# Attention and feed-forward in one kernel: all 32 heads in one sequence, score operands as half-precision high and low parts

## What was changed

All 32 heads run in one sequence with one opening. The opening holds the norm and transposes of the first sequence, q and k of head 0, 16 values (the first eight heads' half) and two blocks of maxima. The other 48 values, the chunks of head 1, and the second sequence's transposes become side items of steps: four values in each of heads 1 to 4 and 17 to 20, eight transposes in head 14, 16 values in head 15. The split value weights go to DRAM and are read back for that. A value now costs two ScalarE copies and one GpSimd subtraction; its bias is added in the feed-forward half instead. The norm is taken for two groups at a time and applied on ScalarE. q and k are scaled by 16 and staged as float16 high and low parts; scores and maximum tiles read the same float16 tiles, and the separate half-precision copy goes. The core of the diff:

```diff
+QK_SCALE = 16.0
+ROW_SCALE = 32768.0
...
+CHUNKS_OF_ONE = (1, 5, 9, 13)
+LATE_VALUES_AT = (5, 11)
+EARLY_VALUES_AT = (1, 3, 5, 9, 11, 13, 17, 19, 21, 25, 27, 29, 33, 37, 43, 45)
...
+    def side_work(g):
+        work = {}
+        if g == 0:
+            for c, t in enumerate(CHUNKS_OF_ONE):
+                work[t] = ("chunk", 1, c)
+        if g + 2 < HEADS:
+            for c in range(NB):
+                work[(NB // 2 + c // 2) * KT + CHUNKS_AT[c % 2]] = ("chunk", g + 2, c)
+        first = g % H - 1
+        if 0 <= first < KT // 4:
+            for k in range(4):
+                work[k // 2 * KT + LATE_VALUES_AT[k % 2]] = ("value", value_number(g // H, 1, first * 4 + k), 0)
+        if g == H - 2:
+            for k in range(TURNS):
+                work[1 + 4 * k] = ("turn", k // DT, k % DT)
+        if g == H - 1:
+            for tt, t in enumerate(EARLY_VALUES_AT):
+                work[t] = ("value", value_number(1, 0, tt), 0)
+        return work
...
+    def opening_items():
+        order = []
+        for pair in range(NB // 2):
+            groups = range(2 * pair, 2 * pair + 2)
+            order += [("turn", gr, c) for gr in groups for c in range(DT)]
+            order += [("chunk", 0, gr) for gr in groups]
+        maxima = iter([(blk, kt) for blk in range(2) for kt in range(KT)])
+        for tt in range(KT):
+            order.append(("value", tt, 0))
+            order += [("max", *next(maxima)) for _ in range(2)]
+        side = ring = 0
+        for kind, a, b in order:
+            if kind in ("chunk", "max"):
+                yield kind, a, b, side
+                side += 1
+            else:
+                yield kind, a, b, ring
+                ring += 1
...
-        qA = [sb(f"q_hilo{u}", [P, S], F32R) for u in range(2)]
-        kA = [sb(f"k_hihi{u}", [P, S], F32R) for u in range(2)]
-        qB = [sb(f"q_hi_max{u}", [K + 1, S], F32R) for u in range(2)]
-        kB = [sb(f"k_lo_one{u}", [K + 1, S], F32R) for u in range(2)]
-        qM = [sb(f"q_half{u}", [K + 1, S], F16) for u in range(2)]
-        kM = [sb(f"k_half{u}", [K + 1, S], F16) for u in range(2)]
-        half_st = sb("half_st", [P, S], F16)
+        qA = [sb(f"q_hilo{u}", [P, S], F16) for u in range(2)]
+        kA = [sb(f"k_hihi{u}", [P, S], F16) for u in range(2)]
+        qB = [sb(f"q_hi_max{u}", [K + 1, S], F16) for u in range(2)]
+        kB = [sb(f"k_lo_one{u}", [K + 1, S], F16) for u in range(2)]
+        hi_st = sb("hi_st", [P, S], F16)
+        lo_st = sb("lo_st", [P, S], F16)
         qk_new = sb("qk_new", [P, BLK], F32)
-        lo_st = sb("lo_st", [P, S], F32)
+        wv_first = [sb(f"wv_first{k}", [P, S], F32R) for k in range(2)]
...
+            def fill_high(g, cols, full):
+                u = g % 2
+                for dst, src in ((qA[u][0:K, cols], hi_st[0:K, cols]), (kA[u][0:K, cols], hi_st[K:P, cols]),
+                                 (kA[u][K:P, cols], hi_st[K:P, cols]), (qA[u][K:P, cols], lo_st[0:K, cols])):
+                    sp.dma_start(dst, src).then_inc(full, 16)
+            def fill_low(g):
+                u = g % 2
+                for dst, src in ((qB[u][0:K], hi_st[0:K]), (kB[u][0:K], lo_st[K:P])):
+                    sp.dma_start(dst, src).then_inc(low_full, 16)
...
+            def low_value(n):
+                pool.wait_ge(vh_ready, n + 1)
+                nc.gpsimd.tensor_tensor(v_new[:, n % 4, :, K + 1:VW], v_wide[:, :].rearrange("p (h k) -> p h k", k=K),
+                                        v_new[:, n % 4, :, 0:K], ALU.subtract).then_inc(v_ready, 1)
...
+                nc.scalar.activation(qk_new[:, :], ps_aux[:, n % SIDE], ACT.Identity, bias=b_cur[:, 0:1],
+                                     scale=QK_SCALE)\
                     .then_inc(qk_ready, 1)
...
+            def take_value(n, bank):
+                if n:
+                    act.wait_ge(v_ready, n)
+                act.wait_ge(v_kept[n % 4], n // 4 * 16 + 16)
+                nc.scalar.activation(v_wide[:, :], bank, ACT.Copy, scale=V_SCALE)
+                nc.scalar.activation(v_new[:, n % 4, :, 0:K], bank.rearrange("p (h k) -> p h k", k=K), ACT.Copy,
+                                     scale=V_SCALE).then_inc(vh_ready, 1)
...
+                    act.wait_ge(s_full, g * STEPS + t + 1)
+                    act.wait_ge(pv_done, g * STEPS + t + 1)
+                    nc.scalar.activation(p_f[:, r], ps_score[:, bank], ACT.Exp, scale=exp_scale)
+                    nc.scalar.activation(p_h[:, r], ps_score[:, bank], ACT.Exp, scale=exp_scale).then_inc(exp_done, 1)
+                    for kind, a, c, n in items[t - TAKE_LAG] if t >= TAKE_LAG else ():
+                        if kind == "chunk":
+                            take_chunk(a, c, n)
+                        else:
+                            act.wait_ge(aux_full, n + 1)
+                            if kind == "value":
+                                take_value(a, ps_aux[:, n % SIDE])
+                            else:
+                                take_turned(a, c, ps_aux[:, n % SIDE])
+                    tile = scale_tile_at(g, t)
...
-                nc.vector.tensor_copy(hi_w[:, cols], qk_new[:, :]).then_inc(hi_ready, 1)
-                nc.vector.tensor_copy(half_st[:, cols], qk_new[:, :]).then_inc(half_ready, 1)
...
+                nc.vector.tensor_copy(hi_st[:, cols], qk_new[:, :]).then_inc(hi_ready, 1)
...
-                q = qM[u][:, blk * BLK:(blk + 1) * BLK].rearrange("k (p t) -> k t p", t=TB)[:, tt]
-                nc.tensor.matmul(ps_aux[:, bank], q, kM[u][:, ch * BLK:(ch + 1) * BLK],
...
+                q = qA[u][:, blk * BLK:(blk + 1) * BLK].rearrange("k (p t) -> k t p", t=TB)[:, tt]
+                nc.tensor.matmul(ps_aux[:, n % SIDE], q, kA[u][:, ch * BLK:(ch + 1) * BLK],
...
+            def value(n, high, low, bank, full):
+                half, tt = divmod(n, KT)
+                toks, cols = slice(tt * P, (tt + 1) * P), slice(half % 2 * BLK, (half % 2 + 1) * BLK)
+                parts = [(t, w, ct) for ct in range(DT) for t, w in ((xTh, high), (xTh, low), (xTl, high))]
+                for m, (t, w, ct) in enumerate(parts):
+                    mm = nc.tensor.matmul(bank, t[:, ct, toks], w[:, ct, cols],
+                                          start=(m == 0), stop=(m == len(parts) - 1))
+                mm.then_inc(full, 1)
...
+            def head(g, u, maxima, items):
                 for t in range(STEPS):
-                    j, kt = divmod(t, KT)
                     for k in range(2) if t % 2 == 0 else ():
-                        for ahead, blk, of, number in maxima[t + k]:
-                            max_tile((u + ahead) % 2, g + u + ahead, blk, of, (g + u) * STEPS + 2 * KT + t + k,
-                                     (side0 + number) % SIDE)
-                    for gr, c, number in turns[t]:
-                        if c == 0:
-                            pe.wait_ge(ln_step, ((b + 1) * NB + gr + 1) * NORM)
-                        pe.wait_ge(*used.pop(0))
-                        used.append((x_split, b * TURNS + gr * DT + c + 1))
-                        for k in range(TB):
-                            mm = nc.tensor.transpose(ps_aux[:, (side0 + number) % SIDE, k * P:(k + 1) * P],
-                                                     x_all[:, gr, k, c * P:(c + 1) * P], ident[:, :])
-                        mm.then_inc(aux_full, 1)
+                        for to, blk, of, n in maxima[t + k]:
+                            max_tile(to, blk, of, n)
                     if t + AHEAD < STEPS:
-                        score(u, g + u, t + AHEAD)
-                    elif not (last and u == 1):
-                        score(1 - u, g + u + 1, t + AHEAD - STEPS)
+                        score(g, t + AHEAD)
+                    elif g + 1 < HEADS:
+                        score(g + 1, t + AHEAD - STEPS)
+                    for kind, a, c, n in items[t]:
+                        if kind == "chunk":
+                            if a == H and c == 0:
+                                pe.wait_ge(x_split, 2 * TURNS)
+                            project(a, c, n)
+                        if kind == "turn":
+                            if c == 0:
+                                pe.wait_ge(ln_done, NB + a + 1)
+                            pe.wait_ge(*used.pop(0))
+                            used.append((x_split, TURNS + a * DT + c + 1))
+                            turn_x(a, c, ps_aux[:, n % SIDE], aux_full)
+                        if kind == "value":
+                            if a == KT or a == 2 * KT:
+                                pe.wait_ge(wv_back, a // KT * 32)
+                            pe.wait_ge(*used.pop(0))
+                            used.append((vh_ready, a + 1))
+                            value(a, wvh_again, wvl_again, ps_aux[:, n % SIDE], aux_full)
                     if t % 2:
-                        for chunk, number in chunks[t]:
```

(260 more changed lines are left out.)

459 lines of the change are left out of this document (180 added, 279 removed).

## The program it belongs to

```python
def _L0_attn_ref(x, Wq, bq, Wk, bk, Wv, bv, Wo, bo, gamma, beta):
    q = jnp.einsum('bsd,dhk->bshk', x, Wq) + bq      # k and v alike
    scores = jnp.einsum('bqhk,bshk->bhqs', q, k) * scale      # scale = 1 / sqrt(64)
    attn = jax.nn.softmax(scores, axis=-1)
    ctx = jnp.einsum('bhqs,bshk->bqhk', attn, v)
    y = x + jnp.einsum('bqhk,hkd->bqd', ctx, Wo) + bo
    ...                                               # layer norm with gamma and beta
x = x + _layernorm(_L0_attn_ref(_layernorm(x), ...))
x = x + _layernorm(_L0_ffn_ref(_layernorm(x), ...))   # silu(x wg) * (x wu), then wd; hidden width 768
```

## Where the time went without the edit

| what | value |
|---|---|
| profiled execution, its own time | 3000.37 us |
| its span | 2998.6 us |
| granted TensorE clock, mean | 0.979 |
| busy, share of span: PE / DVE / ACT / POOL | 95% / 81% / 83% / 78% |
| stretch 600 to 1200 us (heads): PE / DVE / ACT / POOL busy | 600.00 / 526.79 / 557.44 / 543.55 us |
| one exponential on ScalarE, p_f / p_h | 607 / 610 ns (x2048 each) |
| one low part on GpSimd, p_l | 1302 ns (x1536) |
| one maximum on VectorE | 682 ns (x2048) |

### Its profile

How to read it: one execution, slowest core, us unless ns; L and a number is a source line. 1 busy time by engine, 2 the same in 40 slices (tenths; PEclk the granted TensorE clock), 3 DMA queues, 4 the chain that set the end, 5 groups by cost and what they waited for, 6 DMA issues and landing times. The chain is left out here.

```text
span 2998.6 us, 82490 instructions
## 1 busy us (share of the span) xinstructions
PE 2849.2 (95%) x33632; PEld 2195.3 (73%) x33632; DVE 2421.0 (81%) x4409; ACT 2494.4 (83%) x4763; POOL 2347.6 (78%) x2026
## 2 busy tenths in 40 slices
PE   5799999999999999969999999999999999789997
PEld 4577777777777777756777777777777777567775
DVE  5688888888888888867888888888888888456664
ACT  3599999999999999947999999999999999646554
POOL 4599999999999999936999999999999999314334
PEclk9899999999999999979999999999999999899998
DMA  2623333333333334015233333333333332212110
GB/s 96 163 54 68 73 71 69 67 67 67 67 68 71 69 71 99 17 52 174 55 70 70 70 70 71 70 68 67 67 67 67 71 68 68 84 70 85 43 50 22
DMA packets 211660, 214.06 MB, mean 71 GB/s; under 512 B 158672, under 2 KB 181328, under 8 KB 198992
## 3 DMA queue, kind: packets, MB, share of 16 engines
q1 hardware_dynamic: 211280, 208.79, 29.5%
HBM read 53.16 MB, written 37.88 MB: 30 GB/s over the span
## 5 line engine op out<-in xcount | busy, mean ns | idle before, releaser
L490 POOL TENSOR_TENSOR p_l<-p_f,p_h 128x512 f16<-128x512 f32 x1536 | 1958.1, 1302 | 125.1 <-ACT p_h L556 119.6
L603 DVE TENSOR_REDUCE mx<-ps_aux 128x1 f32<-128x512 f32 x2048 | 1355.7, 682 | 275.8 <-PE ps_aux L769 255.1
L555 ACT ACTIVATE p_f<-ps_score 128x512 f32<-128x512 f32 x2048 | 1240.5, 607 | 60.4 <-PE ps_score L782 4.5
L556 ACT ACTIVATE p_h<-ps_score 128x512 f16<-128x512 f32 x2048 | 1247.7, 610 | 0.0
L806 PEld LDWEIGHTS ps_ctx<-v_hi_one_lo,p_h 128*128 128x128 f16 x16384 | 810.8, 98 | 283.8 <-issue 168.0
L781 PE MATMUL ps_score<-q_hilo,k_hihi 128*128 128x512 f32 x2048 | 1008.4, 492 | 1.9 <-ACT p_h L556 1.9
L806 PE MATMUL ps_ctx<-v_hi_one_lo,p_h 128*128 128x65 f16 (+1 forms) x16384 | 934.6, 195 | 0.8 <-POOL p_l L490 0.8
L782 PE MATMUL ps_score<-q_hi_max,k_lo_one 65*128 65x512 f32 x2048 | 814.9, 398 | 0.0
L806 PE MATMUL ps_ctx<-v_hi_one_lo,p_l 128*128 128x65 f16 x8192 | 793.3, 193 | 0.0
L769 PE MATMUL ps_aux<-k_half,q_half 65*128 65x512 f16 x2048 | 617.9, 382 | 15.8 <-DVE mx L603 15.5
L806 PEld LDWEIGHTS ps_ctx<-v_hi_one_lo,p_l 128*128 128x128 f16 x8192 | 531.7, 98 | 0.0
(11 more groups left out here) (131 smaller groups left out, 2511.6 us busy)
## 6 DMA issues: line engine op xcount, KB each, us to landing
k_hihi<-hi_st SPq DMA_DIRECT2D x64, 512.0 KB, 8.8
v_heads<-v_new SPq DMA_DIRECT2D x64, 258.0 KB, 2.0
v_hi_one_lo<-v_heads SPq DMA_DIRECT2D x32, 516.0 KB, 9.5
q_hilo<-hi_st SPq DMA_DIRECT2D x32, 512.0 KB, 4.4
q_hilo<-lo_st SPq DMA_DIRECT2D x32, 512.0 KB, 6.7
q_hi_max<-hi_st SPq DMA_DIRECT2D x32, 512.0 KB, 4.7
k_lo_one<-lo_st SPq DMA_DIRECT2D x32, 512.0 KB, 7.1
heads<-ctx_n SPq DMA_DIRECT2D x128, 128.0 KB, 2.0
```

Source lines behind the costliest of these rows:

```text
L490: nc.gpsimd.tensor_tensor(p_l[:, r], p_f[:, r], p_h[:, r], ALU.subtract).then_inc(lo_pool, 1)
L555: nc.scalar.activation(p_f[:, r], ps_score[:, bank], ACT.Exp, scale=K ** -0.5)
L556: nc.scalar.activation(p_h[:, r], ps_score[:, bank], ACT.Exp, scale=K ** -0.5).then_inc(exp_done, 1)
L603: nc.vector.reduce_max(mx[:, blk % 2, tt, ch:ch + 1], ps_aux[:, bank], AX_X).then_inc(max_read, 1)
```

## A guess before measuring

The prediction took TensorE to set the pace inside the heads. From 3000 us it took 80, 104 and 50 off and added 88, giving 2854, stated as 2850 us, with a range of 2795 to 2905 us.

## Measured

The kernel now needs 3.5% less time.

The changed kernel takes 2893.89 us (median of four runs, 2893.77 to 2896.84); the kernel before took 3000.10 us beside it. The ratio is 0.9647, 95% interval 0.9631 to 0.9664: 3.5% faster, inside the forecast range and 44 us above the forecast time.

The account below looks back on a forecast made before the run.

Parts of the forecast that it names:

- Float16 scores: In the heads, float16 score matmuls save an estimated 0.04 us a step, about 80 us over 2048 steps.
- The prologue between the sequences: Between the sequences, a gap without exponentials (about 1322 to 1410 us) and some 16 us of head stretch go: about 104 us.
- The opening: Before the heads, ending at about 133 us, it loses 16 values, one head's chunks and some norm work: about 50 us.
- Products moved into the heads: 48 values, some 12 chunks and eight transposes move into the heads, giving back about 88 us of TensorE at 1.38 us each.
- the wait that the forecast expected there: In head 15, with 16 values, ScalarE's two copies a value were to make it wait somewhat; no size given.
- The second sequence's norm: Norm and transposes stretching the head before the prologue some 16 us were counted as gone; no cost at the new place.
- The strongest way to be slower: Moved products hold side banks, about 60 stalls of TensorE 3 us each, no float16 gain: about 3114 us; chance of slower 0.03.

## Review

### Why the prediction was right in direction and 44 us too low

The main cause of the gain is the format of q and k. The heads are bound by TensorE, and a pair of steps costs it 2.04 us with float16 operands instead of 2.13 us. With the format alone changed, the kernel before went from 2999.0 to 2908.0 us, 91 us of the 106 us that the whole change gives. That all heads run in one sequence, with everything that moves along with it, adds only 14 us to it (2908.0 to 2893.9 us), where the forecast's terms for it (104 and 50 us gained, 88 us given back) come to 66 us.

- **Float16 scores, forecast 80 us in the heads.** Right in mechanism and in size: an undisturbed head with four chunks went from 73.75 to 71.24 us, one without chunks from 68.24 to 65.40 us, or 39 and 44 ns a step; 78 us over 32 heads, as three of them gain only 1.5 us each. What the forecast left out is that the format also shortens the opening, by 10 us, and the second prologue, by 4 us, with the format alone. The traces show the wait for the first store of values behind the fills falling from 14.7 to 6.1 us; that the halved bytes do this was not tried by itself.
- **The prologue between the sequences, forecast 104 us.** Right: the last head of the first sequence, with that prologue behind it, took 177.6 us against 68.2 us for its undisturbed neighbour, so 109 us were there to be had (105 us once the format is changed).
- **The opening, forecast 50 us.** Right in the total, 134.2 to 87.4 us, but 10 of these 47 us belong to the format.
- **Products moved into the heads, forecast to give back 88 us.** Mis-sized: about 106 us. The forecast named 48 values, 12 chunks and eight transposes at 1.38 us each; that is 94 us, and its 88 us is the price of 64 of these 68. The eight heads with four values each pay 6.46 us (52 us), the one with 16 values 24 us, the one with eight transposes 12 us, the first head's extra chunks 7 us (its first 3.4 us at a granted clock of 0.50), and the four chunks in each of two heads that had none 11 us. Six matmuls at the float32r pace take 1.38 us; a product that follows float16 matmuls takes 1.50 us of TensorE, as the timeline of a value in the third head shows (first matmul at 253.23 us, next weighing at 254.73 us):

```profile
253.23 0.73 PE L807 MATMUL ps_aux<-wv_again,xTh 128*128 128x512 f32 x2
253.80 0.40 PE L807 MATMUL ps_aux<-wv_again,xTl 128*128 128x512 f32 x1
...
254.73 0.23 PE L847 MATMUL ps_ctx<-v_hi_one_lo,p_h 128*128 128x65 f16 x2
```

  The slow start that the scores lost came back with each product. Where four values lie in a head each costs 1.62 us, some 0.1 us of it waiting; the 16 in one head cost 1.50 us each, so the wait that the forecast expected there did not show. Leaving out half of each moved product saved only 11 us of the 33 us at its own pace: in the heads with four values waits for VectorE to read maxima out of the side banks (the three PSUM banks that maxima and products share) took its place, in the head with 16 values waits for ScalarE's copies. Leaving out one of ScalarE's two copies saved nothing (2895.0 us). So TensorE sets this price, and the emptying of the side banks stands close behind it. In the head with eight transposes it stands in front: of its 12 us, 7.1 us are TensorE's waits for VectorE to empty a transpose's bank (1115 to 1198 us):

```profile
PE ps_aux L793 <- DVE xTl L704: 7.1, 8, 1.3
```

- **The second sequence's norm, forecast at nothing.** This is the step that failed. The forecast counted the 16 us by which the norm and its transposes stretched a head as gone with the old place, and put no cost to the norm's new one. It costs 22 us there: statistics and Newton steps (the iteration for the inverse root of the variance) stretch four heads by 1.7, 6.8, 1.8 and 8.0 us, and two heads with ScalarE's tiles are 1.7 us longer each. With the VectorE part left out, those four heads ran at 71.2 us and the kernel took 2878.1 us instead of 2893.9. A chain of small dependent instructions takes 4.7 us in one piece on the engine that frees the side banks; three banks do not bridge that, and TensorE stops for 3.35 us. Near the end of the stop its granted clock fell to 0.50, for 3.4 us in one of the two heads and for 6.8 us in the other; the heads lost 6.8 and 8.0 us where TensorE was idle for 4.5 and 4.4 us.

Together: 78 + 109 + 47 us gained, 106 + 22 us given back and 3 us more after the heads make 103 us; the two spans (2998.6 and 2895.0 us) differ by 103.6 us. Of the 42 us between this and the forecast sum of 146 us, the norm has 22 and the products 18. The strongest way to be slower, that a product holds its bank and stops TensorE for 3 us each, came only in small: 0.9 us for each of the eight transposes, and about 0.1 us for each value of a head with four; the products' excess over the forecast is 18 us for 68 of them.

What stays open: how much the one sequence would give with float32r operands was not tried. The waits for maxima behind the moved values, for VectorE behind the transposes and the cost of ScalarE's tiles were read from the trace, with no run that takes them away.

### What to carry to other kernels

Where one engine is busy throughout, shortening its instructions pays at once in every step, while work moved from an idle stage into the busy one is paid again in full: here 234 us of gains shrank by 128 us. Price moved work at the place where it lands, with what stands before it on that engine, and price the small serial chains too: their length counts, not their busy time, when the engine that runs them also frees buffers for the bottleneck. A stop of TensorE can cost more than its length: here the granted clock was halved behind it, and 3.4 us more of that made a head 1.2 to 1.4 us longer. Measuring each head from its own first exponential to the next one separates such costs to a tenth of a microsecond.

### What the runs showed of the hardware

- A VectorE instruction on 128x8 float32 elements took 1.08 to 1.10 us while GpSimd ran its subtractions, and 0.17 us from 660.83 us on, when GpSimd's run of six had ended at 660.78 us: a chain of ten that could take 2 us took 4.7. Of the changed kernel's 40 with two inputs of this size, the six that overlapped a GpSimd subtraction took 1.08 to 1.10 us and the other 34 took 0.17 us. The Trainium skill, "SBUF — State Buffer", section "SBUF: two separate sides", says that a VectorE instruction with two SBUF inputs and a GpSimd instruction that reads SBUF hold a shared pair of ports in turn, each for the whole instruction. The trace agrees: the three slow ones in head 7 ended at 658.54, 659.66 and 660.80 us, each some 0.02 us after a GpSimd subtraction (658.52, 659.64 and 660.77 us).
- TensorE stopped for 3.35 us until 662.95 us in head 7, and its granted clock was 0.50 (1.2 GHz) from 664.22 us on for 3.4 us. It stopped as long until 958.14 us in head 11, and the clock was 0.50 from 957.77 us on for 6.8 us. Elsewhere in these two heads it was 1.00.
- The first float32r matmul after float16 ones is slow. The first two of a product took 0.57 us to the third one's start, where the following ones are 0.23 us apart. Six float32r matmuls in a product thus took 1.50 us, and six float16 ones of the same width 1.31 us.
- Float16 score matmuls of 512 columns start 0.22 us apart, with 65 rows and with 128 rows alike.
